# State-space layer: the two in-place products with B of a unit as one instruction over two PSUM banks

### What does this kernel compute?

```python
def _mamba_fwd(hidden_states, ...):              # 512 inner channels, 16 states each
    xz = hidden_states @ in_proj_w.T
    x, z = jnp.split(xz, 2, axis=-1)
    x = silu(conv(x))
    A = -jnp.exp(A_log)
    dt, Bm, C = jnp.split(x @ x_proj_w.T, [DT_RANK, DT_RANK + D_STATE], axis=-1)
    dt = jax.nn.softplus(dt @ dt_proj_w.T + dt_proj_b)
    def step(h, ins):
        dt_t, B_t, C_t, x_t = ins
        dA = jnp.exp(dt_t[:, :, None] * A)
        h = dA * h + dt_t[:, :, None] * B_t[:, None, :] * x_t[:, :, None]
        y = jnp.einsum('bdn,bn->bd', h, C_t)
        return (h, y)
    _, ys = lax.scan(step, h0, xs)
    return (ys + x * D) * silu(z) @ out_proj_w.T
```

### What does the change do?

The two products of a unit become one instruction of 128 x 1024 elements over two neighbouring PSUM banks, with the row of B read twice through a broadcast. It counts its semaphore once where the two counted twice. Both scans wait for that count, and ScalarE's wait before it overwrites a buffer of B is rescaled.

```diff
@@ take_BC
                 if m > 1:
-                    act.wait_ge((s_Bu, s_Ch)[w], (2, 1)[w] * UNITS * (m - 1))
+                    act.wait_ge((s_Bu, s_Ch)[w], UNITS * (m - 1))
@@ drive
                 dve.wait_ge(s_dxb, k + 1)
-                for a in range(2):
-                    b = ps[:, 2 + 2 * (k % 2) + a, :]
-                    dve.tensor_tensor(b, b, Bb[:, par, :], ALU.mult).then_inc(s_Bu, 1)
+                b = ps[:, 2 + 2 * (k % 2):4 + 2 * (k % 2), :]
+                dve.tensor_tensor(b, b, Bb[:, par:par + 1, :].broadcast_to([P, 2, CH]), ALU.mult).then_inc(s_Bu, 1)
@@ scan
                 for a in range(2):
-                    dve.wait_ge(s_Bu, 2 * k + a + 1)
+                    dve.wait_ge(s_Bu, k + 1)
```

### What did one profiled run look like?

How to read it: one execution, slowest core, us unless ns; L and a number is a source line. 1 busy time by engine, 2 the same in 40 slices (tenths; PEclk the granted TensorE clock), 3 DMA queues, 4 the chain that set the end, 5 groups by cost and what they waited for, 6 DMA issues and landing times.

```text
span 3735.5 us, 47174 instructions
## 1 busy us (share of the span) xinstructions
PE 3160.1 (85%) x15038; PEld 1489.1 (40%) x15075; DVE 2305.1 (62%) x3014; ACT 1403.8 (38%) x2308; POOL 1003.1 (27%) x831
## 2 busy tenths in 40 slices
PE   7999489988989898699999977878787887887866
PEld 5666123333333332366666645542222222222212
DVE  3444677766866772112211145534999999999997
ACT  2222026655655567322222211114434434434432
POOL 1000100000000000000000033303666666667665
PEclk9888569999999999899999966668888888988878
DMA  5133721332133120300101032310000000000000
GB/s 175 64 128 118 148 74 21 56 63 42 24 63 55 28 39 24 105 31 31 32 31 32 30 108 95 120 40 17 1 12 17 1 17 17 1 18 12 1 12 18
DMA packets 178715, 179.32 MB, mean 48 GB/s; under 512 B 50742, under 2 KB 155330, under 8 KB 178538
## 3 DMA queue, kind: packets, MB, share of 16 engines
q1 hardware_dynamic: 172394, 160.25, 16.6%
q0 software_dynamic: 6144, 16.79, 1.3%
HBM read 103.19 MB, written 73.79 MB: 47 GB/s over the span
## 4 chain that ended last, share of the span: by engine, by line
PE 61%; DVE 21%; issue 8%; ACT 3%; DMA 2%; POOL 2%; SPq 1%; DVEq 0%; ACTq 0%; POOLq 0%; PEldq 0%
PE ps L1565 57%; DVE hh L1534 8%; DVE mp L1306 4%; DVE ps L1520 3%; POOL Ch L853 2%; DVE tl L1506 2%; PE ps L1774 2%; DVE dt L1507 1%; DMA ks<-qk_parts 1%; ACT Pt L958 1%; DVE te L1505 1%; PE ps L1635 0%; PE ps L1813 0%; SPq L608 0%; PE ps L1756 0%
## 5 line engine op out<-in xcount | busy, mean ns | idle before, releaser
L1306 DVE TENSOR_REDUCE mp<-ps 128x1 f32<-128x1024 f32 (+7 forms) x768 | 669.9, 909 | 269.5 <-PE ps L1565 258.8
L958 ACT ACTIVATE Pt<-ps 128x512 f32<-128x512 f32 (+3 forms) x1280 | 612.5, 538 | 498.3 <-PE ps L1565 490.8
L853 POOL TENSOR_TENSOR Ch<-hh,Cb 128x1024 f32<-128x1024 f32 x256 | 603.2, 2356 | 89.7 <-DVE hh L1534 89.6
L1565 PE MATMUL ps<-dtx,pick 32*128 32x512 f32 x1024 | 336.6, 725 | 209.3 <-DVE hh L1534 208.8
L1534 DVE TENSOR_TENSOR_SCAN hh<-dA,hst,ps 128x512 f32<-128x512 f32 x384 | 468.3, 1260 | 0.0
L1565 PE MATMUL ps<-ks,qs 96*128 96x512 bf16 (+3 forms) x1280 | 391.4, 378 | 89.3 <-DMA ks<-qk_parts 44.1
L1106 ACT ACTIVATE dA<-ps 128x1024 f32<-128x1024 f32 x256 | 261.9, 1023 | 495.6 <-PE ps L1565 495.3
L1565 PE MATMUL ps<-qs,ks 99*128 99x512 bf16 (+3 forms) x1280 | 412.0, 360 | 31.3 <-ACT Pt L958 15.6
L1565 PE MATMUL ps<-dt,WA 32*128 32x512 f32 x1024 | 338.7, 741 | 20.4 <-ACT dA L1106 20.4
L1520 DVE TENSOR_TENSOR ps<-ps,Bb 128x512 f32<-128x512 f32 x512 | 326.2, 682 | 45.4 <-PE ps L1565 45.1
L1365 DVE COPY yb<-ps 128x256 f32<-128x256 f32 x72 | 30.6, 424 | 465.6 <-PE ps L1565 465.6
(11 more groups left out here) (303 smaller groups left out, 4398.3 us busy)
## 6 DMA issues: line engine op xcount, KB each, us to landing
W<-in_L_ffn_w SPq DMA_DIRECT2D x16, 1024.0 KB, 12.0
qk_parts<-q SPq DMA_DIRECT2D x32, 384.0 KB, 2.9
qs<-qk_parts SPq DMA_DIRECT2D x96, 128.0 KB, 6.2
ks<-qk_parts SPq DMA_DIRECT2D x96, 128.0 KB, 8.7
expert_in<-zero SPq DMA_DIRECT2D x9, 1024.0 KB, 10.4
xg<-expert_in SPq DMA_DIRECT2D x72, 128.0 KB, 2.0
expert_out<-yb SPq DMA_DIRECT2D x72, 128.0 KB, 1.7
X<-in_L_attn_x SPq DMA_DIRECT2D x4, 1024.0 KB, 10.0
```

Of the source, the lines that this page charges most:

```text
L853: pool.tensor_tensor(Ch[:, k % 6, :, :], hh[:, k % HRING, :, :], Cb[:, par:par + 1, :].broadcast_to([P, 2, CH]), ALU.mult).then_inc(s_Ch, 1)
L958: act.activation(Pt[:, n % PRING, q0:CH], ps[:, 4 + n % SRING, q0:CH], ACT.Exp, scale=SCALE).then_inc(s_exp, 1)
L1306: dve.tensor_reduce(mp[:, qc, h, t % TPC, k0 // 1024:k0 // 1024 + 1], slot[:, 0:n], AX.X, ALU.max).then_inc(s_free, 1)
L1565: return pe.matmul(o, lhsT, rhs, start=start, stop=stop, **kw)
```

### What were the times without the change?

| | before |
|---|---|
| median of 3 runs | 3734.4 us |
| profiled execution, its own time | 3737.61 us |
| its span in the profile | 3735.5 us |
| TensorE (PE) busy | 3160.1 us, 85% of the span |
| VectorE (DVE) busy | 2305.1 us, 62% |
| ScalarE (ACT) busy | 1403.8 us, 38% |
| GpSimd (POOL) busy | 1003.1 us, 27% |
| DVE busy from 3000 to 3200 us, in the state-space stage | 193.63 of 200 us |
| PE busy there | 159.42 of 200 us |
| POOL busy there | 132.47 of 200 us |
| ACT busy there | 82.25 of 200 us |

### Did it help?

The kernel now needs 0.58% more time.

| | before | after |
|---|---|---|
| median | 3732.9 us (8 runs) | 3756.4 us (8 runs) |
| ratio after to before | | 1.0058, 95% interval 1.0047 to 1.0069 |
| profiled execution, its own time | 3737.61 us | 3750.5 us |
| its span | 3735.5 us | 3748.3 us |
| first product with B, us from the start | 2578.09 | 2570.98 |

The kernel is slower by 0.6%. In the profiled executions the state-space stage is 19.9 us longer (1177.3 against 1157.4). The rest of that pair is the stages ahead, which ended 7 us earlier in the execution of after; they are the same code. VectorE's busy time has not grown, so the loss must lie between its instructions.

The account below looks back on a forecast made before the run. VectorE was taken to pace the state-space stage. Product 1.22 plus handover 0.03 makes 1.25 us against 1.18 to 1.20, times 256 gives 13 to 18 us; less a tenth or so, 14.6 was taken: 3749 us, range 3741 to 3757.

Parts of the forecast that it names:

- 1.22 us for the wide product: State-space stage, VectorE: one 1024-element product over two PSUM banks lasts 1.22 us, as in the stage before.
- A handover costs 0.03 us: Wide product to first scan: a 0.03 us gap, as between two step-size operations, instead of 0.08 us overlap.
- Almost whole into the end: State-space stage: VectorE's change per unit reaches the end 256 times, 13 to 18 us, less a tenth or so.
- The scan could start in overlap in spite of its wait: Opposing case, first scan: a unit takes 1.14 us, 0.04 less, ending near 3724 us; faster by over 0.3% had chance 0.05.

### Why was the prediction right, and which of its terms missed?

The prediction said slower by over 0.3% and 3749 us, within 3741 to 3757; measured were 3756.4 us, 0.6% slower than 3732.9, at the upper end. The way of the loss was right: VectorE paces the state-space stage, one instruction start is saved in each of its 256 units (a unit is the two products with B, now one wide instruction, then two scans), and in exchange the first scan has to wait for the operation just ahead of it. Two terms were mis-sized, in opposite directions, and that the time fell inside the range is in part luck: with the gap as it was and only a tenth hidden, the prediction's own sum gives 37 us and 3771 us, outside it.

**The main cause.** The first scan now waits for the instruction just ahead of it, and that wait costs 0.22 us a unit: from the start of the wide product to the start of the scan it is 1.12 us with no such wait (measured with a scan that reads another tile), and 1.34 with the change. With two products as before, but the first scan waiting for the second, the kernel took 3775.1 us against 3731.8, 43 us more; so the wait makes the loss without the wide instruction. Of the 0.22 us, 0.12 come from the wait as such (the gap behind the product is 0.03 to 0.04 us where the scan itself carries the wait, against a start 0.08 us ahead of the end without it) and 0.10 from its place: written last, it stood in a separate wait instruction between product and scan. With that wait written first the kernel with one product took 3738.4 us, 1.0015 of before, instead of 3756.4; with the scan's other waits moved ahead of the product instead, so that the scan carries its wait for the product too, it took 3740.0.

**"1.22 us for the wide product."** Right: 1.21 us. The saving is right too, in size: 1.12 us against the 1.18 of two products, where the prediction had 1.14 for a scan that starts in overlap.

**"A handover costs 0.03 us"**, the gap between an operation and the next one, which waits for it. This term missed: it was 0.13 us. The prediction took it from two operations of the step size, of which the second carries its wait for the first itself. The scan of the change does not; where it does, the gap is 0.03 to 0.04 us, as the prediction had it. So a unit became 0.16 us longer (1.34 against 1.18), not 0.05 to 0.07, and 256 units 41 us, not 13 to 18.

**"Almost whole into the end", with a tenth or so hidden by TensorE.** This missed the other way. The prediction counted 45 us of waits for TensorE, those ahead of the products with B; with those ahead of the gates VectorE waited 58.8 us for TensorE in the stage before, and 40.8 us after, so 18.0 of the 41 us went into waits that were there anyway. The operations of the step size (L1505 to L1510) took another 3.9 us less; why was not tested. 41 - 18.0 - 3.9 = 19 us, and the stage of the profiled executions grew by 19.9 us. With the wait written first, 0.06 us times 256 is 15.4 us, the waits for TensorE fall by 7.8 us to 51.0 and the step size takes 3.2 us less: 4 us are left, where the stage grew by 6.7 and the kernel by 6.5. Near a half thus went into the waits in these two kernels, but it is no constant rate: with two products and the wait for the second, 256 units grew by 56 us (0.22 each) and the waits fell by only 17.0. Of the 58.8 us before, 8.8 stand at the start of the stage and 4.5 at its end, and neither shrank by more than 0.3 us in any of the three; most of the rest is seven waits of 3.7 to 5.5 us, one in each of the first seven chunks of tokens, 32.8 us in all, and these fell to 21.1 us after the change. A stretch that looks nearly gapless (VectorE busy 193.63 of 200 us) does not show how much of a loss such waits take up.

**"The scan could start in overlap in spite of its wait", 3724 us.** It does not: no form of the wait gave a start ahead of the product's end, the best was 0.03 to 0.04 us behind it.

The Trainium skill, page "VectorE: DVE Perf Modes", section "The DRAIN you can't avoid", reports that a semaphore after each of eight copies costs nothing against one after the last. The runs here differ: with the same instructions, making the first scan wait for the second product instead of the first cost 43 us over 256 units. The measurement decides for this kernel. The Trainium skill, page "Perfetto Trace Analysis", section "Identifying Dependency Chains", says that an instruction that waits for several engines may have wait instructions put ahead of it. That agrees with the compiled program here, and the 0.10 us is what the placement cost.

What stays open: why the separate wait costs 0.10 us and not less is not shown, only that it goes with the place. Two products with the wait for the second carried by the scan were not run, so the 0.12 and 0.10 us are shown for the wide product alone. Whether the other operations of VectorE with several waits would gain from another order was not tried either.

### What carries over to other kernels?

Two instructions in a row on VectorE hid each other's completion here: while the consumer waited for the first of them, the second covered the latency. Fusing them saved one start (0.06 us) and uncovered the completion (0.12 us), so even the best form of the fused kernel, 3738.4 us, stayed 6.5 us behind the kernel before. What follows for other kernels, and was not tried here: fuse where something independent stands between the producer and its consumer. Where a wait for the operation just ahead can't be avoided, write it so that the consuming instruction carries it itself, and let waits that are met early stand in the separate instructions; here that brought the loss from 23.5 to 6.5 us without moving any work.

### What did the runs show of the hardware that was not expected?

A scan on VectorE with both tensor inputs in SBUF took 2.4 us on average, where the scan with one of them in PSUM took 1.25. It does so only beside GpSimd: the 32 of 256 such scans that met no operation of GpSimd took 1.21 to 1.28 us, and one beside GpSimd's product of 2.35 us ended about one scan's length after that product. The runs are those in which the first scan of each unit reads dt times x in SBUF and waits for no product. The groups of the kernel with one product show the two kinds side by side, and the last line is the kernel with two:

```profile
L1534 DVE TENSOR_TENSOR_SCAN hh<-dA,hst,dtx 128x512 f32<-128x512 f32 x192 | 461.5, 2404 | 0.0
...
L1534 DVE TENSOR_TENSOR_SCAN hh<-dA,hst,ps 128x512 f32<-128x512 f32 x192 | 239.8, 1249 | 0.0
...
L1535 DVE TENSOR_TENSOR_SCAN hh<-dA,hst,dtx 128x512 f32<-128x512 f32 x192 | 450.9, 2348 | 0.0
```

The time counts as busy, so nothing in the waits gives it away; the kernel took 3954.9 us with it and two products, 223 us more than before. The Trainium skill, page "SBUF — State Buffer", section "SBUF: two separate sides", says that a VectorE instruction with two SBUF inputs and a GpSimd operation that reads SBUF exclude each other for a whole instruction. The trace agrees: in the kernel with two products GpSimd's product ran from 3033.02 to 3035.37 us, and the scan that had started at 3033.92 ended at 3036.45, 1.08 us behind it.
